# An LSTM recurrence on one core: f's sum from two columns instead of three, h0 in two float16 parts, low weights made on VectorE, and a later load of x

## What was changed

The columns of f's sum become two: the three input parts go into the second column, which the high part of h uses, by three identity matmuls with 4 columns each, in place of one with 8 and one with 4. Of o's three input parts the third is put after i's last matmul. Nothing is halved ahead of the loop: ScalarE uses one scale for g and half of it for f, i and o. The VectorE instruction that made 1 + tanh(o) in every step is gone; the scan that makes h's low part takes tanh(o) and a column of ones instead. Ahead of the loop h0 is split in two float16 parts and multiplied with the float16 weights, into columns of the o bank that one scan adds; `w_lo` is made on VectorE in two pieces; ScalarE makes the second group's input sums; the recurrent weights come in two loads, and the rest of x is loaded when the second has landed.

```diff
-        sum_by = sb("sum_by", [P, N, X_PARTS])
+        sum_f_by = sb("sum_f_by", [P, N, 2])
+        sum_g_by = sb("sum_g_by", [P, N, 3])
         h_ring = sb("h_ring", [P, U, M, B])
-        tanh_o = sb("tanh_o", [P, M, B])
...
-            sp.dma_start(wh_sb[:], w_h.rearrange("(k p) n -> p k n", p=P)).then_inc(wh_in, 16)
+            sp.dma_start(wh_sb[:, 0], w_h[0:P]).then_inc(wh0_in, 16)
+            sp.dma_start(wh_sb[:, 1], w_h[P:2 * P]).then_inc(wh1_in, 16)
+            sp.dma_start(h0_sb[:], h0_p.rearrange("p m b -> p (m b)")).then_inc(h0_in, 16)
             sp.dma_start(bias_sb[:], bias).then_inc(bias_in, 16)
-            sp.dma_start(h0_sb[:], h0_p).then_inc(h0_in, 16)
+
+            sp.wait_ge(wh1_in, 16)
             sp.dma_start(x_sb[:, LAG + first:], x_p[:, first:]).then_inc(x_rest_in, 16)
...
-            pool.wait_ge(w_max_done, 1)
-            pool.partition_all_reduce(w_top[:], w_max[:], P, RMAX).then_inc(w_top_done, 1)
-            pool.wait_ge(w_hi_done, 2)
-            pool.tensor_tensor(w_lo[:], w_scaled[:], w_hi[:], ALU.subtract).then_inc(w_lo_done, 1)
+            pool.wait_ge(max_done, 3)
+            pool.partition_all_reduce(all_top[:], all_max[:], P, RMAX).then_inc(top_done, 1)
...
-            def put_one(ps, g, u, start):
-                for part in range(X_PARTS):
-                    mm = pe.matmul(ps, ident[:], xw_sb[:, :, u // HALF, g:g + 1, u % HALF, part], start=(start and part == 0),
-                                   stop=(not start and part == X_PARTS - 1), skip_group_check=True)
+            def put(ps, g, u, start, parts=range(X_PARTS)):
+                for part in parts:
+                    mm = pe.matmul(ps, ident[:], xw_sb[:, :, u // HALF, g, u % HALF, part],
+                                   start=(start and part == 0), stop=(not start and part == X_PARTS - 1), skip_group_check=True)
                 return mm
...
-            def step(r, u, inputs):
+                return pe.matmul(out, w_tile(wx_sb, m, g, k), x_sb[:, LAG + first * U:LAG + last * U, k, :],
+                                 start=(k == 0), stop=(k == KD - 1))
+
+            def step(r, u):
...
-                pe.wait_ge(f_sum_done, t + 1)
-                put_beside(f_ps, F, u_next, True)
-                pe.wait_ge(g_sum_done, t + 1)
+
+                if t > 0:
+                    pe.wait_ge(f_sum_done, t)
+                put(f_ps[:, :, 1], F, u_next, True)
+                if t > 0:
+                    pe.wait_ge(g_sum_done, t)
                 put_beside(g_ps, G, u_next, True)
-                if inputs:
-
-                    chunk, k = divmod(u, KD)
-                    if t == 0:
-                        pe.wait_ge(xw_whole_done, 2 * M * AHEAD)
-                    elif k == 0:
-                        pe.wait_ge(xw_read, C * r + chunk)
-                    mm = input_product(chunk, k, slice((r + AHEAD) * U + LAG, (r + AHEAD + 1) * U + LAG), U)
+                j, n = divmod(t, BLOCK * U)
+                if n < C * KD and blocks[j:]:
+
+                    chunk, k = divmod(n, KD)
+                    if k == 0:
+                        pe.wait_ge(xw_read, C + C * j + chunk)
+                    mm = input_product(chunks_ps[:, chunk, 0:BLOCK * UB], chunk, k, *blocks[j])
                     if k == KD - 1:
                         mm.then_inc(xw_done, 1)
                 pe.wait_ge(cell_in_done, 2 * (t + 1))
-                put_one(i_ps, I, u_next, True)
+                put(i_ps[:, :, 0], I, u_next, True)
                 pe.wait_ge(tanh_o_done, t + 1)
-                put_one(o_ps, O, u_next, True)
-                pe.wait_ge(h_hi_done, 2 * (t + 1))
+                put(o_ps[:, :, 0], O, u_next, True, range(2))
+                pe.wait_ge(h_hi_done, t + 1)
                 low_weights(f_ps, F)
...
                 low_part(i_ps, I).then_inc(i_done, 1)
+                put(o_ps[:, :, 0], O, u_next, False, range(2, X_PARTS))
                 high_part(o_ps, w_hi, O)
                 high_part(o_ps, w_lo, O)
                 low_part(o_ps, O).then_inc(o_done, 1)
...
-            pe.wait_ge(h0_scaled, 1)
-            pe.wait_ge(wh_halved, 1)
-            for g, ps in ((F, f_ps[:, :, 1]), (G, g_ps[:, :, 1]), (I, i_ps[:, :, 0]), (O, o_ps[:, :, 0])):
-                for m in range(M):
-                    for k in range(M):
-                        pe.matmul(ps[:, m], w_tile(wh_sb, m, g, k), h0_sb[:, k],
-                                  start=(m == 0 and k == 0), stop=False, skip_group_check=True)
+            pe.wait_ge(w_hi_done, M)
+            pe.wait_ge(h0_done, 1)
+            for g in range(4):
+                both_parts(first_ps[:, g], g, start=(g == 0))
             pe.wait_ge(ident_made, 2)
-            pe.wait_ge(cleared, 6)
-            for ps in (f_ps, g_ps):
-
-                pe.matmul(ps[:, :, 0], ident[:], h_parts[:, 0], start=False, stop=False, skip_group_check=True)
             pe.wait_ge(xw_cut, 1)
-            put_beside(f_ps, F, 0, False).then_inc(f_done, 1)
-            put_beside(g_ps, G, 0, False).then_inc(g_done, 1)
-            put_one(i_ps, I, 0, False).then_inc(i_done, 1)
-            put_one(o_ps, O, 0, False).then_inc(o_done, 1)
-            pe.wait_ge(w_lo_done, 1)
+            for g in range(4):
+                put(first_ps[:, g, :, 2], g, 0, False)
+            pe.wait_ge(w_lo_done, M)
+            for g in range(4):
+                mm = low_weights(first_ps[:, g], g)
+            mm.then_inc(first_done, 1)
             pe.wait_ge(w_last_done, 2)
             pe.wait_ge(x_rest_in, 16)
...
-            act.wait_ge(wh_halved, 1)
-            act.wait_ge(scales_done, 2)
-            act.activation(w_scaled[:], wh_sb[:], ACT.Copy, scale=scale_w[:, 0:1]).then_inc(w_hi_done, 1)
...
+            for k in range(M):
+                act.activation(w_hi[:, k], wh_sb[:, k], ACT.Copy, scale=scale_w[:, 0:1]).then_inc(w_hi_done, 1)
...
+            act.wait_ge(xw_whole_done, 2 * M)
+            act.wait_ge(bias_scaled, 1)
+            for chunk in range(C):
+                act.activation(xw_whole[:, 1, :, chunk], chunks_ps[:, chunk, UB:2 * UB].rearrange("p (q n) -> p q n", q=2),
+                               ACT.Identity, bias=bias_sb[:, chunk:chunk + 1], scale=scale_a[:, 0:1]).then_inc(xw_read, 1)
...
-            dve.tensor_scalar(wx_sb[:, :, 0:3 * H], wx_sb[:, :, 0:3 * H], 0.5, None, ALU.mult)\
-               .then_inc(wx_halved, 1)
...
+                dve.wait_ge(w_hi_done, k + 1)
+                dve.scalar_tensor_tensor(out=w_lo[:, k], in0=wh_sb[:, k], scalar=scale_w[:, 0:1], in1=w_hi[:, k],
+                                         op0=ALU.mult, op1=ALU.subtract).then_inc(w_lo_done, 1)
...
+            def first_step_sums():
+
+                dve.wait_ge(first_by_done, 1)
+                dve.wait_ge(first_done, 1)
+                dve.tensor_tensor_scan(flat(first_sums), flat(first_by), first_cols, 0.0, ALU.mult, ALU.add)\
+                   .then_inc(first_sums_done, 1)
 
             def add_f(t):
 
-                dve.wait_ge(f_done, t + 1)
-                dve.tensor_tensor_scan(f_sums, sum_flat, f_cols, 0.0, ALU.mult, ALU.add).then_inc(f_sum_done, 1)
+                dve.wait_ge(f_done, t)
+                dve.tensor_tensor_scan(f_sums, flat(sum_f_by), f_cols, 0.0, ALU.mult, ALU.add).then_inc(f_sum_done, 1)
 
             def add_g(t):
-                dve.wait_ge(g_done, t + 1)
-                dve.tensor_tensor_scan(g_sums, sum_flat, g_cols, 0.0, ALU.mult, ALU.add).then_inc(g_sum_done, 1)
+
+                dve.wait_ge(g_done, t)
+                dve.tensor_tensor_scan(g_sums, flat(sum_g_by), g_cols, 0.0, ALU.mult, ALU.add).then_inc(g_sum_done, 1)
...
-            def open_o(t):
-                dve.wait_ge(tanh_o_done, t + 1)
-                dve.tensor_scalar(low_by[:, :, 2], o_tanh, 1.0, None, ALU.add).then_inc(h_hi_done, 1)
```

More of the change, by code:

```diff
@@ L19 @@
 AHEAD = 2
+BLOCK = 1
 LAG = 2
@@ L60, in lstm_residual @@
         w_last = sb("w_last", [P, M, 2, H], F16)
-        w_scaled = sb("w_scaled", [P, M, 4 * H])
         bias_sb = sb("bias_sb", [P, C])
-        w_max = sb("w_max", [P, 1])
-        w_top = sb("w_top", [P, 1])
+        all_max = sb("all_max", [P, M + 1])
+        all_top = sb("all_top", [P, M + 1])
+        tops = sb("tops", [P, 2])
         scale_w = sb("scale_w", [P, 1])
         scale_a = sb("scale_a", [P, 1])
-        unscale = sb("unscale", [P, 1])
+        scale_h0 = sb("scale_h0", [P, 1])
+        unscale = sb("unscale", [P, 2])
         xw_sb = sb("xw_sb", [P, M, 2, SLOTS, HALF, X_PARTS, B], BF16)
@@ L72, in lstm_residual @@
         ident = sb("ident", [P, P], BF16)
-        h0_sb = sb("h0_sb", [P, M, B])
+        h0_sb = sb("h0_sb", [P, N])
+        h0_low_scaled = sb("h0_low_scaled", [P, N])
+        first_by = sb("first_by", [P, 4 * N, 3])
+        first_sums = sb("first_sums", [P, 4 * N, 3])
         low_by = sb("low_by", [P, N, 4])
         h_all = sb("h_all", [P, 36], F16)
-        sum_by = sb("sum_by", [P, N, X_PARTS])
```

(201 more changed lines are left out.)

54 lines of the change are left out of this document (4 added, 50 removed).

## The program it belongs to

```python
xW = jnp.einsum('ntd,dg->ntg', x, Wx) + b
c0 = jnp.zeros_like(h0)

def step(carry, xw_t):
    prev_h, prev_c = carry
    a = xw_t + prev_h @ Wh
    i = jax.nn.sigmoid(a[:, :Hdim])
    f = jax.nn.sigmoid(a[:, Hdim:2 * Hdim])
    o = jax.nn.sigmoid(a[:, 2 * Hdim:3 * Hdim])
    g = jnp.tanh(a[:, 3 * Hdim:])
    next_c = f * prev_c + i * g
    next_h = o * jnp.tanh(next_c)
    return ((next_h, next_c), next_h)
_, hs = jax.lax.scan(step, (h0, c0), jnp.swapaxes(xW, 0, 1))
...
x = x + _L0_cond_ref(x, cond_1024, L0_cond_Wx, L0_cond_Wh, L0_cond_b)
```

## The kernel as it stood

| | |
|---|---|
| time, median of 3 runs | 1863.44 us (1862.8 to 1863.56) |
| the profiled execution: time, span | 1865.5 us, 1863.7 us |
| TensorE busy (PE) | 1848.1 us, 99%, 53210 matmuls |
| VectorE busy (DVE) | 1329.0 us, 71% |
| ScalarE busy (ACT) | 920.8 us, 49% |
| granted TensorE clock | 1.0 |
| a step near the end, without an input product (start of one f sum, L469, to the next) | 1845.81 to 1847.61 us |

### One profiled run, no edit

How to read it: one execution, slowest core, us unless ns; L and a number is a source line. 1 busy time by engine, 2 the same in 40 slices (tenths; PEclk the granted TensorE clock), 3 DMA queues, 4 the chain that set the end, 5 groups by cost and what they waited for, 6 DMA issues and landing times.

```text
span 1863.7 us, 123078 instructions
## 1 busy us (share of the span) xinstructions
PE 1848.1 (99%) x53210; PEld 1842.8 (99%) x53210; DVE 1329.0 (71%) x9825; ACT 920.8 (49%) x6645; POOL 5.8 (0%) x8
## 2 busy tenths in 40 slices
PE   8999999999999999999999999999999999999998
PEld 8999999999999999999999999999999999999997
DVE  5777777777777777777777777777777777777776
ACT  3445444555555554455454555444554445544543
POOL 1000000000000000000000000000000000000000
DMA  2000000000000000000000000000000000000000
GB/s 93 4 5 4 4 4 5 4 4 5 4 4 4 4 4 5 4 4 4 4 26 5 4 4 4 4 4 4 5 4 15 5 4 4 4 4 4 5 14 6
DMA packets 2241, 14.17 MB, mean 8 GB/s; under 512 B 416, under 2 KB 672, under 8 KB 1568
## 3 DMA queue, kind: packets, MB, share of 16 engines
q1 hardware_dynamic: 1696, 6.30, 0.9%
HBM read 4.20 MB, written 2.10 MB: 3 GB/s over the span
## 4 chain that ended last, share of the span: by engine, by line
PE 98%; DVE 1%; issue 0%; DMA 0%; ACT 0%; POOLq 0%; SPq 0%; POOL 0%; DVEq 0%
PE xw_ps L241 25%; PE o_ps L229 12%; PE i_ps L229 12%; PE f_ps L216 7%; PE f_ps L222 6%; PE g_ps L222 6%; PE g_ps L216 6%; PE o_ps L235 6%; PE i_ps L235 6%; PE o_ps L209 4%; PE i_ps L209 3%; PE f_ps L204 2%; PE g_ps L204 2%; PE g_ps L205 1%; PE f_ps L205 1%
## 5 line engine op out<-in xcount | busy, mean ns | idle before, releaser
L241 PE MATMUL xw_ps<-x_sb,wx_sb 128*128 128x32 f32 (+1 forms) x2016 | 616.5, 401 | 6.9 <-DVE wx_sb L366 6.9
L241 PEld LDWEIGHTS xw_ps<-x_sb,wx_sb 128*128 128x128 f32 x2016 | 505.9, 312 | 6.9 <-DVE wx_sb L366 6.9
L331 ACT ACTIVATE f_sum_ps<-f_sum_ps 128x4 f32<-128x4 f32 x1024 | 161.8, 158 | 668.6 <-DVE f_sum_ps L469 668.6
L229 PE MATMUL i_ps<-h_all,w_hi 128*128 128x2 f16 x4092 | 393.0, 165 | 0.0
L209 PEld LDWEIGHTS i_ps<-xw_sb,ident 128*128 128x128 bf16 x3072 | 372.9, 174 | 0.0
L469 DVE TENSOR_TENSOR_SCAN f_sum_ps<-sum_by,f_ps 128x12 f32<-128x12 f32 x1024 | 191.8, 187 | 242.2 <-PE f_ps L222 206.3
L229 PEld LDWEIGHTS i_ps<-h_all,w_hi 128*128 128x128 f16 x4092 | 266.2, 104 | 0.0
L491 DVE TENSOR_SCALAR low_by<-tanh_o 128x4 f32<-128x4 f32 x1024 | 176.4, 172 | 125.7
L216 PE MATMUL f_ps<-h_all,w_lo 128*128 128x2 f16 x4092 | 263.0, 169 | 1.9
L478 DVE SCALAR_TENSOR_TENSOR scan_plus<-f_sum_ps,c_half 128x4 f32<-128x4 f32 x1024 | 168.5, 165 | 121.6 <-ACT f_sum_ps L331 0.2
L222 PE MATMUL g_ps<-h_all,w_hi 128*128 128x4 f16 x4092 | 253.4, 168 | 0.0
(11 more groups left out here) (82 smaller groups left out, 4908.9 us busy)
## 6 DMA issues: line engine op xcount, KB each, us to landing
x_sb<-x_p SPq DMA_DIRECT2D x1, 1984.0 KB, 10.3
wx_sb<-w_x SPq DMA_DIRECT2D x1, 1024.0 KB, 5.2
wh_sb<-w_h SPq DMA_DIRECT2D x1, 1024.0 KB, 7.0
out_p<-out_sb SPq DMA_DIRECT2D x1, 1020.0 KB, 4.1
out_p<-out_sb SPq DMA_DIRECT2D x1, 512.0 KB, 2.9
out_p<-out_sb SPq DMA_DIRECT2D x1, 448.0 KB, 2.7
out_p<-out_sb SPq DMA_DIRECT2D x1, 68.0 KB, 1.6
x_sb<-x_p SPq DMA_DIRECT2D x1, 64.0 KB, 4.9
```

Source lines behind the costliest of these rows:

```text
L229: pe.matmul(ps[:, m, 0], w_tile(w, m, g, k), h_parts[:, 1, k], start=False, stop=False, skip_group_check=True)
L241: return pe.matmul(xw_ps[:, chunk * n * B:(chunk + 1) * n * B], w_tile(wx_sb, m, g, k), x_sb[:, ts, k, :], start=(k == 0), stop=(k == KD - 1))
L331: act.activation(tanh_f, f_sum, ACT.Tanh, scale=unscale_reg).then_inc(tanh_f_done, 1)
```

## On the chip

The kernel now needs 1.2% more time.

The kernel after takes 1886.21 us (1886.03 to 1886.38), the kernel before 1863.43 us: a ratio of 1.0122, with a 95% interval of 1.0106 to 1.0138. It is slower by 22.8 us. The profiled executions lie 20.8 us apart (1886.29 and 1865.5 us; the profiled one of before was 2.1 us above its median).

What follows compares the result with a forecast made beforehand. The prediction took the loop to be bound by the recurrence and TensorE's queue, almost level, with TensorE issuing nearly all the time. 1863.4 + 16 - 4 = about 1876 us, 8 times in 10 between 1864 and 1885 us.

Steps and rivals of the forecast that it cites:

- a longer loop (+16 us): In the loop: f's third identity matmul adds 27 ns on TensorE, lengthening 992 steps by 16 ns each, about +16 us.
- old wait of TensorE for h's high part: In each step, ahead of f's low-weight matmuls: TensorE's only slack, 11 ns, which the added matmul would fill.
- the loop begins about 4 us sooner: Ahead of the loop: no halving, subtraction moved to VectorE in two halves, first products in float16; about -4 us.
- The strongest way to the other side: In the loop: TensorE has over 11 ns hidden slack, the recurrence alone sets the pace; about 1853 us; faster, chance 0.16.
- The 6 ns that it gave to the shorter sum: In the recurrence: f's sum reading 8 columns instead of 12 shortens it by some 6 ns, an estimate.

## Looking back

### Why the prediction was wrong

The prediction was 1876 us, with a range that ended at 1885 us; the kernel took 1886.21 us, against 1863.43 us before. It was expected to be slower for a longer loop (+16 us) and to win a little ahead of the loop (-4 us). The direction and the main cause were right; the term for the stretch ahead of the loop had the wrong sign.

**The main cause: a 53rd matmul in a loop that TensorE's queue limits.** The prediction said that f's third identity matmul costs 27 ns of the queue, that 11 ns of it fill an old wait of TensorE for h's high part, and that 16 ns are left in each of 992 steps, +16 us. Measured in the two profiles: a step went from 1.7967 to 1.8133 us, 16.6 ns, 16.5 us in all, and the old wait shrank from 11 to 1.6 ns a step. In the last steps, which have no input product, a step of the kernel after falls to 1.791 us, while one of the kernel before stays at 1.798 us: the queue sets the one, the recurrence the other. With f's sum put back to three columns and two matmuls, and nothing else undone, the kernel took 1873.19 us, 13 us less; with the two-column sum kept and only the 53rd matmul left out, it took 1866.53 us. So the shorter sum (8 columns instead of 12) does help the recurrence, by 7 to 10 ns a step (7 by the medians, 10 by the profiles), but it had to pay 27 ns of TensorE time for it, and TensorE had only the wait of 11 ns to give.

**The step that failed: "the loop begins about 4 us sooner".** It began 4.4 us later (28.14 against 23.75 us, by the loop's first matmul with f's high weights), and 8.4 of the missing 10 us lie here. The estimate counted the work that went from the path: the halving, and GpSimd's subtraction that made `w_lo`, which takes 4.05 us. That work did go. But in these runs GpSimd waits, with nothing in the profile to end it, for 5.8 to 11.0 us where it goes from a select or a subtraction to the all-reduce or back (memsets start without it), and they point to a state that one execution leaves to the next (inferred: no run put another program in between). The old subtraction on GpSimd was not only work: it stood last, so that GpSimd ended on a subtraction, the next execution's select ran at 1.42 us, and the all-reduce could start at 11.30 us, 0.2 us after its input was there. Without it GpSimd ends on the all-reduce, and the next execution waits twice: the select started at 11.28 us and the all-reduce at 19.34 us instead of 11.30 us. One small GpSimd subtraction behind the all-reduce, which nothing reads, gave 7.8 us back (1878.39 us): the loop then began at 20.08 us, 3.7 us sooner than before, so GpSimd's late start costs 28.14 - 20.08 = 8.1 us and turned a gain of 3.7 us into a loss of 4.4 us. The kernel before with its subtraction moved to VectorE, and nothing else changed, showed both waits and took 4.4 us more than the unchanged one beside it (1874.10 against 1869.71 us).

The trace of the kernel before had the sign of it: GpSimd's subtraction there carries an idle time of 6.25 us that "issue" ended, which is to say that nothing in the profile did. Only part of it was a wait for inputs: the last of them, `w_hi`, was done at 15.05 + 1.99 = 17.04 us, and the subtraction began at 18.66 us. With a subtraction behind the all-reduce whose inputs lay ready, the same passage took 8.49 us. The prediction priced the subtraction at its own time and read nothing into the wait ahead of it. In the other profiles such a wait is mostly longer: 7.23 to 10.78 us in the two of the kernel after, 8.49 and 9.51 us with the added operation, and 5.84 and 10.99 us in the kernel before with its subtraction on VectorE. What GpSimd does in that time was not shown; the runs show only where the waits stand and what moves them.

**What was right by its terms.** With f's three columns put back and a small subtraction behind GpSimd's all-reduce the rest of the change was worth 4.2 us (1864.66 against 1868.82 us in the same session), and the loop began at 20.05 us, 3.7 us sooner than before, so the 4 us that the prediction gave to the beginning were there but for GpSimd's waits. The strongest way to the other side, that TensorE hides more slack beside the float32 input product and the kernel comes out faster, at 1853 us, fails. The 6 ns that it gave to the shorter sum were an estimate, and the runs gave 7 to 10 ns; but the slack is not there: that product holds the queue for 0.42 to 0.43 us in both kernels, and the 37 starts in front of it in the kernel after stand 26.8 ns apart on average, the 35 before 26.9 ns.

**What the sum leaves.** 16.5 + 4.4 us make 20.9 us, and the spans differ by 20.8 us. The medians differ by 22.8 us, because the profiled execution of the kernel before was 2.1 us above its own median. Counted by the medians, the loop's share is 22.8 - 4.4 = 18.4 us, some 2 us more than the 16 us that were forecast.

### What to carry to other kernels

Where two limits lie on top of each other, set a gain on one against what it costs on the other (here 7 to 10 ns a step from the shorter sum against 20 to 23 ns for the 53rd matmul): count the instructions that a shorter sum adds to the busy queue, and read the slack of that queue from how much longer the group behind a wait is than its twin without one (263.0 against 251.7 us). An engine that is off the path may leave something behind for the next execution, as the first select at 1.42 and at 11.28 us suggests; before its last operation is taken away, look at what the profile charges to "issue" in front of it, 6.25 us here. Where a kernel that runs again and again begins with a select on GpSimd and ends there on an all-reduce, try a cheap subtraction behind the all-reduce; here it gave 7.8 us. What it gives when another program runs in between was not measured.

### What the runs showed of the hardware that was not expected

- GpSimd's first wait goes with the operation that its program ends on, which points to the execution before: the first select starts at 1.41 to 1.42 us where the program ends on a GpSimd subtraction, and at 11.19 to 11.91 us where it ends on the all-reduce.
- The pace of the recurrence differed between sessions, that of TensorE's queue did not. The kernel before took 1863.43, 1869.71 and 1868.82 us in three sessions, the kernel after 1886.21 and 1886.37 us in two. Steps that the recurrence sets come in lengths some 7 ns apart, with next to nothing between: from one start of f's `w_hi` matmuls to the next, 517 of 1022 steps in the profile of the kernel before took 1793 or 1794 ns and 505 took 1799 or 1800 ns; with f's three columns put back 1021 took 1799 or 1800 ns; with one of f's input parts left out 465 took 1786 or 1787 ns and 557 took 1793 or 1794 ns. If every step moved by one such length, that would be 1022 x 6.7 ns = 6.8 us (an estimate), about what separates the sessions of the kernel before. Between two kernels that the recurrence sets, a difference of that size can come from this alone. Why a step takes one length or the other stays open, and the two later sessions ran on two different chips, so that session and chip can't be told apart.
- A TensorE that is busy for 99% of the span tells nothing of its slack: both kernels show 99% (1848.1 of 1863.7 us and 1860.0 of 1884.5 us), one with 11 ns of wait in a step and one with 1.6 ns.
